# Cross-attention of a latent transformer block: the value products of two units in every odd slot, none in even ones

### What is the reference?

```
q = (layernorm(x) @ Wq + bq);  k = ctx @ Wk + bk;  v = ctx @ Wv + bv        # ctx (4, 4096, 192)
attn = clip(einsum('bhqd,bhkd->bhqk', q, k) * 16**-0.5, -10000, 10000)
attn = softmax(attn, axis=-1)
x = x + einsum('bhqk,bhkd->bqhd', attn, v).reshape(4, 256, 256) @ Wo + bo
```

### What does the change do?

Even slots keep maxima and scores; odd slots do maxima, the value products of the slot before and of their own, and scores. ScalarE copies the finished value sums out of PSUM behind the exponential of slot 5 in place of ahead of it. Waits, buffers and instructions stay as they are.

```diff
@@ -627,7 +627,9 @@
                         turn_maxima(i, r - 1)
                     if jj == 7:
                         output(i, r - 2)
-                    values(i, r, jj)
+                    if jj % 2:
+                        values(i, r, jj - 1)
+                        values(i, r, jj)
                     scores(i, r, jj)
 
             pe.wait_ge(s["pick2"], 2)
@@ -670,9 +672,9 @@
                 for jj in range(UNITS):
                     if jj == 3:
                         rows(i, r - 1)
+                    exps(i, r, jj)
                     if jj == 5:
                         take_values(i, r - 2)
-                    exps(i, r, jj)
 
             periods(act, period)
 
```

### Where does the old version spend its time?

The page is one execution under the profiler, slowest core; times in us unless marked ns, Lnnn a source line. Parts: engine busy times, 40 slices in busy tenths (PEclk is TensorE's granted clock), DMA queues, the critical chain, the costliest instruction groups (busy, mean ns, idle before and its releaser), DMA issues. The chain is left out here.

```text
span 1568.8 us, 31617 instructions
## 1 busy us (share of the span) xinstructions
PE 1416.3 (90%) x12136; PEld 925.6 (59%) x12136; DVE 1133.6 (72%) x1787; ACT 786.7 (50%) x1017; POOL 95.7 (6%) x71
## 2 busy tenths in 40 slices
PE   5788863999999999999999999877988999999999
PEld 3677761444444444444444444344767999999998
DVE  7567646788898888888888888365757466655554
ACT  1233330577777777777777777702751122222221
POOL 2122215000000000000000000021000000000000
PEclk9899985799999999999999999988997999999999
DMA  4999999967668667766766771016413011111100
GB/s 119 297 339 339 338 333 129 137 96 100 96 94 115 93 94 103 101 94 95 104 98 94 109 98 19 1 49 208 107 36 109 28 55 54 37 45 53 53 0 27
DMA packets 116996, 176.40 MB, mean 112 GB/s; under 512 B 13119, under 2 KB 77643, under 8 KB 113803
## 3 DMA queue, kind: packets, MB, share of 16 engines
q1 hardware_dynamic: 116874, 174.75, 53.7%
HBM read 111.61 MB, written 62.00 MB: 111 GB/s over the span
## 5 line engine op out<-in xcount | busy, mean ns | idle before, releaser
L695 DVE TENSOR_REDUCE mx<-psum 128x2 f32<-128x1024 f32 x512 | 616.2, 1221 | 73.8 <-PE psum L555 57.7
L650 ACT ACTIVATE probs<-psum 128x1024 f32<-128x1024 f32 x512 | 523.8, 1024 | 173.8 <-PE psum L578 171.5
L595 PE MATMUL psum<-probs,v_st 128*17 128x256 f32 x4096 | 331.2, 388 | 4.5 <-ACT probs L650 2.5
L578 PEld LDWEIGHTS psum<-q_st,k_st 50*128 50x128 f32 x2048 | 154.4, 186 | 230.4 <-issue 132.8
L555 PE MATMUL psum<-k_st,q_st 50*128 50x512 f32 x1024 | 234.2, 453 | 58.2 <-ACT pick L641 30.1
L578 PE MATMUL psum<-q_st,k_st 50*128 50x256 f32 x2048 | 260.7, 333 | 8.2 <-DVE mx L695 5.0
L1352 ACT ACTIVATE hid<-psum,b_cur 128x512 f32<-128x512 f32 x128 | 88.2, 689 | 252.0 <-PE psum L1320 235.1
L1332 PEld LDWEIGHTS psum<-w_parts,hid_parts 128*128 128x128 f32 x1536 | 185.4, 192 | 0.6
L1332 PE MATMUL psum<-w_parts,hid_parts 128*128 128x256 f32 x1536 | 185.6, 283 | 0.0
L1320 PE MATMUL psum<-x_parts,w_parts 128*128 128x512 f32 x768 | 180.7, 397 | 0.0
L1320 PEld LDWEIGHTS psum<-x_parts,w_parts 128*128 128x128 f32 x768 | 146.7, 192 | 31.0 <-issue 0.3
(11 more groups left out here) (163 smaller groups left out, 1454.0 us busy)
## 6 DMA issues: line engine op xcount, KB each, us to landing
k_st<-k_parts SPq DMA_DIRECT2D x192, 256.0 KB
k_parts<-kparts SPq DMA_DIRECT2D x64, 512.0 KB, 5.1
v_heads<-vals SPq DMA_DIRECT2D x16, 1088.0 KB, 8.7
v_st<-v_heads SPq DMA_DIRECT2D x32, 544.0 KB, 13.8
w<-in_e_w SPq DMA_DIRECT2D x16, 1024.0 KB, 5.1
ctx_a<-in_ctxT SPq DMA_DIRECT2D x32, 256.0 KB, 4.7
ctx_b<-in_ctxT SPq DMA_DIRECT2D x32, 128.0 KB, 4.6
q_st<-q_parts SPq DMA_DIRECT2D x64, 50.0 KB
```

Source lines behind the costliest of these rows:

```text
L578: mm = pe.matmul(psum[:, s_banks(jj) + h, k * T:k * T + T], k_st[b][rows, c * P:c * P + P], q_st[b][rows, :], start=True, stop=True)
L595: mm = pe.matmul(psum[at:at + VW, PV_BANK + of[1] % 2, 0:T], v_st[b][:, h, c * VW:c * VW + VW], probs[:, u % RING, h, k * T:k * T + T], st ...
L650: act.activation(probs[:, u % RING], psum[:, s_banks(jj):s_banks(jj) + 2, :], ACT.Exp).then_inc(s["exp"], 1)
L695: v.tensor_reduce(mx[:, r % 2, jj, :], psum[:, m_banks(jj):m_banks(jj) + 2, :], AX.X, ALU.max).then_inc(s["m_read"], 1)
```

### How long did it take before?

| | before |
|---|---|
| median of 3 runs (lowest, highest) | 1584.44 us (1576.52, 1586.06) |
| profiled execution: time, span | 1570.54 us, 1568.8 us |
| PE busy (TensorE matmuls) | 1416.3 us, 90% |
| DVE busy (VectorE) | 1133.6 us, 72% |
| ACT busy (ScalarE) | 786.7 us, 50% |
| L695 DVE reduce of the maxima, x512 | 616.2 us, mean 1221 ns |
| L650 ACT exponential, x512 | 523.8 us, mean 1024 ns |
| L595 PE value products, x4096 | 331.2 us, mean 388 ns |
| L578 PE scores, x2048 | 260.7 us, mean 333 ns |
| L555 PE maxima, x1024 | 234.2 us, mean 453 ns |

### What did the forecast say?

A loop through TensorE, ScalarE and VectorE, not VectorE's nearly filled time, bounds the kernel; a second value block lengthens it from 2.61 to 3.0 to 3.16 us, +3.0 us a period, some +90 us over 32: 1670 us, range 1645 to 1695.

### Faster or slower?

New time over old: 1.0479, so slower.

The changed kernel takes 1656.48 us (median of 4 runs, 1655.04 to 1657.83) against 1580.48 us for the kernel before (4 runs): ratio 1.0479, 95% interval 1.0442 to 1.0515, 76 us slower.

A forecast was written before the change was run, and what follows sets the result against it.

The forecast's parts named there:

- a loop through TensorE and ScalarE: Cross-attention: maxima wait for the exponential two slots earlier; this loop sets 2.61 us a pair, 3.0 to 3.16 after the change.
- Two blocks together: Odd slot's two value blocks back to back: at most 1.10 us, estimated 0.95 if joining them saves a switch.
- TensorE idles behind the even slot: During the odd slot's exponential TensorE has only the even maxima and scores, about 0.75 us, and idles some 0.8.
- The period: Sixteen cross-attention slots: from 22.8 us to 25.8, or +3.0; over 32 periods some +90 us, a little less at the ends.
- The copy behind the exponential of slot 5: ScalarE's copy of the value sums, 0.37 us, moved behind that exponential, lies in ScalarE's slack: worth nothing.
- The other side: Joined blocks cost far less than two, VectorE's 2.44 us sets the pair: 40 us saved, 1540 us; faster by over 1%: 0.03.

### Why was the prediction right, and where its terms were off?

The forecast was 1670 us, slower, in a range of 1645 to 1695; the kernel took 1656.5 us.

**What bounds the kernel.** The forecast named a loop through TensorE and ScalarE and not the busiest engine: the maxima of a slot overwrite the banks of the scores two slots earlier, so they wait for that exponential; value products (a block of them for each slot) and scores follow on the same engine. That was right, and it is the main cause of the outcome. The change puts both value blocks, in place of one, into the turn of this loop that belongs to the odd slots. In the trace the pair of slots went from 2.61 to 3.03 us: maxima to values 0.42, two blocks 0.99, scores to exponential 0.55, exponential and signal 1.07. Two runs show that this is the chain. With only the odd slots' exponentials issued as two halves, which makes each about 0.06 us longer, the kernel took 1668.8 us and a period of sixteen slots grew by some 0.5 us; with the same split on the even slots alone it took 1654.3 us, no more than the changed kernel. And with the joined blocks put behind the odd scores TensorE no longer waited for the exponential at all, but the two blocks then stood in a loop through VectorE's reduce of 3.24 us, and the kernel took 1676.1 us.

**Two blocks together.** The forecast bounded them by 1.10 us (twice 0.55) and estimated 0.95 if joining saves a switch; they took 0.99. The Trainium skill, "TensorEngine Tiling (Array Packing)", section "Key Properties", says that changing the tiling mode drains TensorE. The trace agrees in kind: counted from the maxima's weight load, the scores, which split the rows as the maxima do, follow at 0.34 (708.13 to 708.47, the even slot), while the value products, over all 128 rows, follow at 0.42, and one block joined to another saves 0.11 of 1.10. That the drain is what these tenths are wasn't tried apart. The forecast's 0.95 was a guess that no row gave.

**TensorE idles behind the even slot.** Forecast some 0.8 us a pair of slots, measured 0.65. The forecast took only the 0.75 us of the even maxima and scores off the 1.62 us between odd scores and the next gated maxima; the load of the even maxima starts 0.23 us behind those scores, and with that its own terms give 0.64. The freed time isn't used, since what comes next in TensorE's order waits for the exponential of the odd slot. With the even block moved into that idle stretch, behind the even scores, a pair of slots took 2.81 us at the full clock, set by VectorE's reduce and the block between the even scores and the next maxima. The kernel still took 1661.8 us, because TensorE's clock was halved in 13 stretches of it, an estimated 43 us.

**The period.** This is the term that was mis-sized. A period is sixteen slots, the step from one copy of the value sums to the next. The forecast compared 25.8 us after with 22.8 before and came to 3.0 us a period, some 90 us in all. Measured were about 25.6 after and, leaving out the short last two steps that the mean of 22.8 had included, 23.0 before: 2.6 us for each of 29 periods, 75 us, 2.2 us in the last but one, where the step went from 21.61 to 23.80, and nothing in the last (18.78 and 18.76). That makes the 77.3 us by which the first copy of value sums and the last moved apart. Of the 0.4 us by which a period was put too high, some 0.2 lie on either side (25.6 for 25.8, 23.0 for 22.8).

**The copy behind the exponential of slot 5.** The move of ScalarE's copy of the value sums was forecast as worth nothing, and so it was: with the copy alone put back ahead of that exponential the kernel took 1650.7 us, ratio 1.0462 (1.0418 to 1.0507) against 1.0479 (1.0442 to 1.0515), and first to last copy 783.9 us against 784.5.

**The other side.** The forecast's way to a faster kernel was that joined blocks cost far less than two and VectorE's 2.44 us of reduces sets the pair of slots. Joined blocks saved 0.11 us; for a pair of 2.44 us in place of 3.03 the two blocks would have had to take 0.40 us, not 0.99. VectorE, far from setting the pair, idled 145.6 us ahead of its reduces where it had idled 73.8.

**What an exponential in two halves costs.** Ahead of the run it was put at 0.15 to 0.3 us and it measured 0.06, because the second half started 0.50 us after the first though each lasts 0.60. The Trainium skill, "VectorE: DVE Perf Modes", section on the TRN2 errata, gives ScalarE reading PSUM 172 cycles beside one per element at 1.2 GHz, an estimated 0.14 us more for one more instruction. The single duration agrees to some 5% (an estimated 0.57 by the page, 0.60 in the trace for 512), but in the trace the overlap takes more than half of the addition away.

### What carries over to other kernels?

Before moving work to another place on an engine, draw each loop of waits that closes over several engines, with the program order of the moved work in it, and add the work only to the loops in which it stands between the wait and the signal; the same work can be free in one place and cost its full length in another. Joining two blocks saved 0.11 us here, but it put both into one turn of the loop, which had held one (0.44 us more in it), and in the other turn TensorE stood idle for the room that this left (0.65 us). When means over a repeated stage are compared, leave out its short first and last turns on both sides.

### What did the runs show of the hardware that wasn't expected?

Less work for TensorE can leave its clock at half and cost far more than it saves. With half of the value products left out the clock, 0.50 ahead of the cross-attention as in the other kernels, didn't rise to stay: the granted clock was 0.50 to 0.56 in most of the cross-attention (1.2 in place of 2.4 GHz), and the kernel took 1828.6 us, 172 us more than with all of them. With the even value block behind the even scores the clock fell to 0.50 in 13 stretches, one of some 30 us and the others of 4 to 15, and the mean over the program was 0.922; an estimated 43 us were lost that way. The longest followed a wait of TensorE of 1.16 us for VectorE, but four other waits of 1.14 to 1.20 us had no fall behind them, and other falls followed waits of 0.82 and 0.83 us. The changed kernel, with TensorE idle for 0.65 us in six of every eight pairs of slots, kept the granted clock at 1.00 from 360 to 1060 us. Busy shares don't tell the two apart: in an 80 us stretch PE was busy 64 us at full clock in the changed kernel, and 74 us at the lower one with half of the value products out, where each product lasts longer (maxima 0.80 us in place of 0.50). What in TensorE's work makes the difference wasn't tried and stays open.
